# A transformer layer on one core: the third stage's first product from three float32r products, and its statistics over two tiles at once

### What does this kernel compute?

```python
def _L0_ffn_ref(x, W_base, b_base, A_s, B_s, A_r, B_r, W_router, b_router):
    base_out = jax.lax.stop_gradient(jnp.einsum('bsd,df->bsf', x, W_base) + b_base)
    shared_out = jnp.einsum('bsr,rf->bsf', jnp.einsum('bsd,dr->bsr', x, A_s), B_s)
    gates = jax.nn.softmax(jnp.einsum('bsd,de->bse', x, W_router) + b_router, axis=-1)
    topk_w, topk_i = jax.lax.top_k(gates, TOP_K)
    w_per_e = jnp.sum(topk_w[..., None] * jax.nn.one_hot(topk_i, E, dtype=x.dtype), axis=2)
    h = jnp.einsum('bsd,edr->bser', x, A_r)
    hw = h * w_per_e[..., None]
    routed_out = jnp.einsum('bser,erf->bsf', hw, B_r)
    return base_out + shared_out + routed_out

x = L0_attn_x
x = x + _L0_attn_ref(_layernorm(x, axis=-1), ...)   # 16 heads, 4 key heads, rope, then W_out
x = x + _L0_ffn_ref(_layernorm(x, axis=-1), ...)
```

### Which lines change?

The first product of the third stage, a float32 product of `xhat_t` and `wf`, becomes the sum of three float32r products: high half by high half, high by low, and low by high. ScalarE rounds a set to its high half `xt_h` in a second copy out of PSUM, and GpSimd subtracts that from `xhat_t` to get `xt_l`; the weights are split once, late in the attention, on the same two engines. The halves lie in buffers of queries and keys that the attention no longer reads. The statistics of a set's two tiles, before two `bn_stats` and two `bn_aggr`, become one `bn_stats` that reads the tiles interleaved, so that its even and odd elements are the two tiles; the variance and the mean are taken directly from its six numbers, with the division by the count in the instruction that adds epsilon.

```diff
+        set_stats = sb("set_stats", [P, 2, 6])
...
+        wf_h, wf_l = (a.rearrange("p (c n) -> p c n", n=NF) for a in (
+            k3[2][:, 0:DC * NF], q3[4][:, :, :].rearrange("p h t -> p (h t)")[:, 0:DC * NF]))
+        xt_h, xt_l = (q3[e][:, :, :].rearrange("p q (f c n) -> p q f c n", f=FSET, c=DC) for e in range(2))
...
-        def set_statistics(dve, k, q, u):
-            slot = FSET * q + u
-            nc.vector.bn_stats(stats[:, slot, :], xs[:, FSET * k + u, :]).then_inc(c_norm, 1)
-
-        def set_aggregate(dve, k, q, u):
-            slot = FSET * q + u
-            if not isinstance(k, int) or k >= 2:
-
-                dve.wait_ge(c_xhat, FSET * (k - 2) + u + 1)
-            dve.wait_ge(c_norm, 2 * FSET * k + FSET + u)
-            dve.sem_inc(apart, 1)
-            nc.vector.bn_aggr(moments[:, slot, :], stats[:, slot, :]).then_inc(c_norm, 1)
+        def set_statistics(dve, k, q):
+
+            if k >= 2:
+
+                dve.wait_ge(c_xhat, FSET * (k - 1))
+            nc.vector.bn_stats(set_stats[:, q, :],
+                               xs[:, FSET * k:FSET * (k + 1), :].rearrange("p t d -> p d t")).then_inc(c_norm, 1)
 
         def set_variance(dve, k, q):
             slots = slice(FSET * q, FSET * (q + 1))
-            dve.wait_ge(c_norm, 2 * FSET * (k + 1))
-            nc.vector.tensor_scalar(var_eps[:, slots], moments[:, slots, 1], EPS, None,
-                                    ALU.add).then_inc(c_var, 1)
+            dve.wait_ge(c_norm, k + 1)
+            nc.vector.tensor_scalar(var_eps[:, slots], set_stats[:, q, :].rearrange("p (t k) -> p t k", k=3)[:, :, 2],
+                                    1.0 / D, EPS, ALU.mult, ALU.add).then_inc(c_var, 1)
...
             act.wait_ge(c_ff, FREE + k - 1)
-            nc.scalar.copy(xhat_t[:, FSET * q:FSET * (q + 1)].rearrange("p f c n -> p (f c n)"),
-                           ps[:, bank_cxt, :]).then_inc(c_xts, 1)
+            bank = ps[:, bank_cxt, :].rearrange("p (f c n) -> p f c n", f=FSET, c=DC)
+            nc.scalar.copy(xt_h[:, q], bank)
+            nc.scalar.copy(xhat_t[:, FSET * q:FSET * (q + 1)], bank).then_inc(c_xts, 1)
+
+        def set_low(pool, k, q):
+
+
+            pool.wait_ge(c_xts, FREE + k + 1)
+            nc.gpsimd.tensor_tensor(xt_l[:, q], xhat_t[:, FSET * q:FSET * (q + 1)], xt_h[:, q],
+                                    ALU.subtract).then_inc(c_xtl, 1)
...
+                    if n == UNITS - 14:
+                        pool.wait_ge(c_wf_high, 1)
+                        nc.gpsimd.tensor_tensor(wf_l, wf[:, :, :], wf_h, ALU.subtract).then_inc(c_wf_low, 1)
+                    if n in (UNITS - 5, UNITS - 1):
+                        k = (n - UNITS + 5) // 4
+                        set_low(pool, k, k)
...
+                    if n == UNITS - 15:
+
+                        nc.scalar.copy(wf_h, wf[:, :, :]).then_inc(c_wf_high, 1)
...
                 def step(k, q):
+                    if real(k + 2):
+                        set_low(pool, k + 2, q)
                     if real(k + 4):
                         set_rstd(pool, k + 4, q)
...
-                    if real(k + 4):
-                        set_statistics(dve, k + 4, q, 0)
...
                     if real(k + 4):
-                        set_statistics(dve, k + 4, q, 1)
+                        set_statistics(dve, k + 4, q)
...
-                    if real(k + 4):
-                        set_aggregate(dve, k + 4, q, 0)
-                        set_aggregate(dve, k + 4, q, 1)
...
-                    pe.wait_ge(c_xts, FREE + k + 1)
+                    if k == 0:
+                        pe.wait_ge(c_wf_low, 1)
+                    pe.wait_ge(c_xtl, k + 1)
                     for u in range(FSET):
                         if k >= ff_sets:
                             pe.wait_ge(c_y, FSET * (FREE + k - ff_sets) + u + 1)
                         for c in range(DC):
-                            mm = nc.tensor.matmul(paths(k, u)[:, 0:NF],
-                                                  xhat_t[:, FSET * q + u, c, :],
-                                                  wf[:, c, :], start=(c == 0), stop=(c == DC - 1))
+                            for i, (a, w) in enumerate(((xt_h, wf_h), (xt_h, wf_l), (xt_l, wf_h))):
+                                mm = nc.tensor.matmul(paths(k, u)[:, 0:NF], a[:, q, u, c, :], w[:, c, :],
+                                                      start=(c == 0 and i == 0), stop=(c == DC - 1 and i == 2))
                     mm.then_inc(c_ff, 1)
```

More of the change, by code:

```diff
@@ L566, in layer_kernel @@
         c_xts = sem("c_xts")
+        c_xtl = sem("c_xtl")
+        c_wf_high = sem("c_wf_high")
+        c_wf_low = sem("c_wf_low")
         c_ff = sem("c_ff")
@@ L620, in set_rstd @@
             pool.wait_ge(c_minus, k + 1)
-            nc.gpsimd.tensor_tensor(centre[:, slots], moments[:, slots, 0], minus[:, slots],
+            nc.gpsimd.tensor_tensor(centre[:, slots], set_stats[:, q, :].rearrange("p (t k) -> p t k", k=3)[:, :, 1],
+                                    minus[:, slots],
                                     ALU.mult).then_inc(c_rstd, 1)
@@ L1088, in _ @@
                         k = (n - UNITS + 16) // 4
[L1089 to L1092, removed]
+                        set_statistics(dve, k, k % 2)
                         set_variance(dve, k, k % 2)
```

### What does the profiler show before the change?

One profiled execution on the slowest core, in us unless ns is written; L12 is line 12 of the kernel. 1 busy time (PEld: TensorE's weight loads), 2 busy tenths in 40 slices (PEclk: granted clock), 3 DMA queues, 4 the chain that ended last, 5 costly groups with the idle time before them and its releaser, 6 DMA issues. The chain is left out here.

```text
span 1218.1 us, 19812 instructions
## 1 busy us (share of the span) xinstructions
PE 1170.5 (96%) x5824; PEld 497.3 (41%) x5824; DVE 848.7 (70%) x1347; ACT 994.8 (82%) x2101; POOL 815.1 (67%) x907
## 2 busy tenths in 40 slices
PE   7994989999999999999999999999999999999997
PEld 5862223333333333333333333333333333333664
DVE  6877666777777777777777777777777777773586
ACT  4654888998899899898989899999899998897342
POOL 6770898777777777777777777777777777778220
PEclk9995999999999999999999999999999999999998
DMA  8565211112121111111121212221222222100011
GB/s 263 191 196 157 55 39 50 50 50 50 50 49 50 48 49 49 47 45 41 43 48 47 50 50 51 50 50 50 50 50 51 50 50 50 37 3 2 18 61 61
DMA packets 64763, 74.58 MB, mean 61 GB/s; under 512 B 25761, under 2 KB 39826, under 8 KB 64658
## 3 DMA queue, kind: packets, MB, share of 16 engines
q1 hardware_dynamic: 64098, 72.54, 22.1%
q10 hardware_dynamic: 560, 0.79, 0.2%
HBM read 53.36 MB, written 19.92 MB: 60 GB/s over the span
## 5 line engine op out<-in xcount | busy, mean ns | idle before, releaser
L1046 DVE TENSOR_REDUCE negm<-ps 128x1 f32<-128x1024 f32 x512 | 625.2, 1223 | 285.9 <-PE ps L838 285.9
L767 POOL TENSOR_TENSOR key_sums<-key_sums,probs 128x512 f32<-128x512 f32 x384 | 490.4, 1277 | 218.7 <-ACT probs L1008 208.4
L1008 ACT ACTIVATE probs<-ps 128x512 f32<-128x512 f32 x1024 | 558.1, 603 | 75.9 <-PE ps L853 70.7
L867 PE MATMUL ps<-probs,vg 128*64 128x512 f32 x2048 | 550.3, 616 | 1.0 <-ACT probs L1008 0.8
L958 ACT ACTIVATE ps<-ps,negm 128x1024 f32<-128x1024 f32 x256 | 279.5, 1092 | 13.0 <-DVE negm L1046 13.0
L838 PE MATMUL ps<-k,q 48*128 48x512 f32 x1024 | 258.0, 504 | 19.0 <-ACT ps L958 15.6
L838 PEld LDWEIGHTS ps<-k,q 48*128 48x128 f32 x1024 | 97.0, 187 | 427.4 <-issue 245.7
L853 PE MATMUL ps<-q,k 50*128 50x512 f32 x1024 | 208.8, 403 | 3.2 <-ACT probs L1008 2.4
L867 PEld LDWEIGHTS ps<-probs,vg 128*64 128x64 f32 x2048 | 107.1, 135 | 159.1 <-ACT probs L1008 93.3
L764 POOL TENSOR_TENSOR key_sums<-probs 128x512 f32<-128x512 f32 x64 | 81.4, 1272 | 53.9 <-ACT probs L1008 53.9
L853 PEld LDWEIGHTS ps<-q,k 50*128 50x128 f32 x1024 | 97.3, 186 | 25.7 <-ACT probs L1008 16.7
(11 more groups left out here) (86 smaller groups left out, 889.1 us busy)
## 6 DMA issues: line engine op xcount, KB each, us to landing
q<-qk_parts SPq DMA_DIRECT2D x384, 64.0 KB, 2.8
qk_parts<-parts_t SPq DMA_DIRECT2D x16, 512.0 KB, 4.3
k<-qk_parts SPq DMA_DIRECT2D x64, 128.0 KB
vg<-v_rows SPq DMA_DIRECT2D x32, 256.0 KB, 8.2
v_rows<-v_out SPq DMA_DIRECT2D x8, 512.0 KB, 5.3
k<-qk_parts SPq DMA_DIRECT2D x64, 64.0 KB
q<-shift_rows SPq DMA_DIRECT2D x256, 2.0 KB
out_dram<-v_out SPq DMA_DIRECT2D x16, 256.0 KB, 2.2
```

The costliest lines, as they stand in the source:

```text
L767: nc.gpsimd.tensor_tensor(total, total, new, ALU.add).then_inc(b_sum, 1)
L867: mm = nc.tensor.matmul(ps[h * DV:(h + 1) * DV, bank_ctx, :], vg[pb // 2 % KRING][:, kt, :], probs[:, n % RING, h, :], start=(kt == 0), st ...
L1008: nc.scalar.activation(probs[:, n % RING, h, :], ps[:, bank_scores(n, h), :], ACT.Exp).then_inc(b_exp2, 1)
L1046: nc.vector.tensor_reduce(negm[:, pb % 4, j % TPB:j % TPB + 1], ps[:, bank:bank + 2, :], AX.XY, ALU.max, negate=True).then_inc(b_max, 1)
```

### What were the times without the change?

| | |
|---|---|
| median of 3 runs | 1219.9 us (1218.48 to 1220.12) |
| profiled execution | 1219.9 us, span 1218.1 us |
| busy in the span: PE, DVE, ACT, POOL | 1170.5, 848.7, 994.8, 815.1 us |
| granted TensorE clock | 0.984 |
| stretch 1144.72 to 1179 us (third stage), 34.28 us: PE, DVE, ACT, POOL busy | 33.85, 29.36, 16.32, 9.54 us |
| stretch 1120 to 1125 us (end of the attention), 5 us: PE, DVE, ACT, POOL busy | 4.21, 1.57, 4.65, 4.48 us |
| stretch 1125 to 1130 us, 5 us: the same | 3.06, 0.69, 0.80, 2.72 us |

### What was expected?

TensorE was taken to set the pace over most of the third stage, VectorE close behind; 6.4 us from some 15 sets plus 0.5 us for the first less 1.5 us lost gives 5.4 us: 1214.5 us, range 1212.3 to 1217.6 us.

### What happened to the run time?

Slower: a run takes 1.3% more time than it did.

With the change the kernel takes 1236.6 us (1235.7 to 1237.3) against 1220.0 us; the ratio is 1.0133, with a 95% interval of 1.012 to 1.0146. It is slower by about 16 us. The profiled execution has a span of 1234.3 us.

The account below looks back on a forecast made before the run.

Parts of the forecast that it names:

- fit into idle time within the stage: Third stage: ScalarE's extra copy and GpSimd's 128x512 difference were to fit into idle time, with no cost counted.
- The end of the attention: GpSimd's differences of weights and first tiles go ahead of its key sums, where TensorE waited 1.94 us; 1.5 us lost.
- TensorE's saving: Third stage's first product: twelve float32r products take 2.0 to 2.1 us instead of 2.52; TensorE at about 3.95 us a set.
- The lower of the two figures given for one product: Third stage: 374 float32r columns take 0.167 us if about 0.01 us is fixed, at most 0.175 us in proportion.
- VectorE's saving: Third-stage statistics: one 0.7 us instruction for two of 0.417, two aggregations gone; 0.3 us less a set, to 3.9 us.
- The step without the hold: Third stage: 4.0 us a set around the engines' ring, 0.4 to 0.45 us less in some 15 sets, 6.4 us.
- the first set: Start of the third stage: VectorE waits for nothing but the product there, giving about 0.5 us more.
- the 6.9 us that had been counted ahead of the loss: Third stage: the gains of 6.4 us from some 15 sets and 0.5 us from the first, before 1.5 us lost.

### Why the forecast of 1214.5 us was wrong

**The cause of the measured outcome.** The change was to gain 5.4 us and lost 16 us, mainly because GpSimd's new difference of two 128x512 arrays in each step of the third stage holds up VectorE (15.3 us), and also because its difference of the weights delays the end of the attention (4.8 us). In each of the 14 steps with such a difference an elementwise instruction of VectorE with both inputs in SBUF fell into the time of the difference and did not end before it: the comparison of the gates (`above`) took 0.890 us on average instead of 0.228 us, 1.13 us in most sets. Most steps took 5.05 us, where a step took 4.38 us on average before. With these differences alone taken out of the third stage, the comparison took 0.232 us, a step 4.15 us, and the kernel 1221.3 us instead of 1236.6 us. A difference that nothing reads, put into the unchanged kernel, did the same to another instruction (0.786 us instead of 0.167 us) and made that kernel slower by a factor of 1.0054 (1.0033 to 1.0075), though no engine waited for its result. A smaller part of the 15.3 us came with TensorE's clock: between 1150 and 1160 us, where the first holds left TensorE busy for 2.69 of 5 us, the granted clock was 0.81 and 0.84 and one step took 6.08 us. Before, and without the differences, it was 1.00 there.

The Trainium skill says this in "SBUF — State Buffer", section "Who interferes with whom": a VectorE instruction with two SBUF inputs contends with a GpSimd instruction that reads SBUF. Of the pair of SBUF ports that the two engines share it says that whoever issues first has it for the whole instruction, while the other fully blocks. The traces agree for GpSimd's 128x512 differences: the held instructions end 0.02 to 0.16 us after them, and a sum with one input in PSUM, issued 0.05 us after a difference had begun, kept its 0.42 us. They don't agree for GpSimd's power on 128x2, 0.69 us by its record: a comparison with two SBUF inputs that began 0.05 us after it took its usual 0.22 us. The runs show the hold and what ends it; that the ports are its reason is the page's statement and was not tested apart.

**The step that failed: the 128x512 difference "fit into idle time within the stage".** The forecast put its price at nothing, because GpSimd had idle time there. GpSimd did have it, and TensorE did not wait for the result; but the difference held up VectorE, and in the third stage it cost 15.3 us. The trace before already had the sign of it, at the end of the attention (timeline; start, us, what):

```profile
1104.45 2.70 POOL L767 TENSOR_TENSOR key_sums<-key_sums,probs 128x512 f32<-128x512 f32 x2
...
1106.32 0.86 DVE L600 TENSOR_SCALAR var_eps<-moments 128x2 f32<-128x2 f32 x1
```

Adding a constant to two numbers per partition took 0.86 us here, and 0.17 us in the third stage, where GpSimd did nothing of that size. It has a single input in SBUF and was held all the same: it ended at 1107.18 us, 0.03 us after GpSimd's two key sums. One group with a minimum of 169 ns and a maximum of 900 ns was the hint to ask what else ran at the time.

**The end of the attention: 1.5 us were counted, 4.5 to 6.5 us were lost.** This term was sized from a wait seen at the very end, TensorE's 1.94 us for GpSimd's key sums. GpSimd sits in a chain there: its key sums free the buffers of the probabilities, and its product goes ahead of ScalarE's context copy, behind which ScalarE's next probabilities are queued. The difference of the weights, 1.78 us, made TensorE wait 1.30 us, and after that the granted clock was 0.72 and 0.60 over two stretches of 5 us that had 1.00 before. The products of one unit with the values, 1.08 us at the full clock, took 1.97 us there: the lower of the two levels, 1.2 GHz. Without this difference the kernel took 1231.8 us, 4.8 us less, and the clock in these stretches was 1.00. It stayed at 1.00 also in an execution with the difference and the same code up to there, after a wait of 1.31 us; that one lost 4.5 us ahead of the third stage and not 6.5 us, so the clock's part is an estimate of 2.1 us.

**TensorE's saving: right.** Twelve float32r products of 374 columns were forecast at 2.0 to 2.1 us in place of 2.52 us, in proportion from products of 256 columns; they took 2.07 us. (The lower of the two figures given for one product, 0.167 us, does not come out of a spacing of 0.12 us with 0.01 us of it fixed, which gives 0.171 us; 0.173 us was measured.)

**VectorE's saving: forecast 0.3 us a set, measured 0.12 us.** The statistics alone in the unchanged kernel took VectorE's set from 4.11 to 3.99 us. The one long statistics instruction took 0.69 us, as estimated. But the two short ones and the aggregations had stood between instructions that depend on each other, where VectorE would have waited anyway: with them gone it waits 0.28 us for ScalarE's exponential, and the long instruction stands in one gap instead of two. In the changed kernel without any difference nothing was left even of this: VectorE's set took 4.05 to 4.13 us from the third set on, not the 3.9 us of the forecast.

**The step without the hold: forecast 4.0 us, measured 4.15 us.** TensorE's parts were 0.47, 0.44, 1.13 and 2.08 us. The first of them, the two transposes of `hw`, was forecast to stay, and grew with a later `hw`: it was ready only 0.04 us before the products ahead of the transposes ended. In two steps of the kernel before it was ready 0.19 and 0.30 us before, and the transposes added 0.33 and 0.22 us. The forecast also read the step before too long, 4.45 us from one pair of products: from the first `hw` to the sixteenth, 15 steps, the kernel before took 65.7 us, 4.38 us a step. With every difference gone, so that only what was forecast as gain remains, the same took 62.3 us. So the steps gained 3.4 us and not 6.4 us; the first set gave 0.55 us, where 0.5 us had been forecast. The whole kernel then took 0.9971 (0.9958 to 0.9985) of the time before, or 3.5 us less (2.0 us between the medians), and not the 6.9 us that had been counted ahead of the loss.

**The sum of what was measured.** By the medians, taking the differences of the data out of the third stage gave back 15.3 us, and taking out the difference of the weights 4.8 us, which is 20.1 us; taking out all of them, with the two differences of the first tiles, gave back 18.0 us. So the parts don't add up exactly. The runs are separate, and the intervals of their ratios reach 1.6 to 2.6 us to either side. The loss of 16.6 us is these 18.0 us less the 1.4 us by which the median without any difference lies under the 1220.0 us of the kernel before.

### What carries over to other kernels?

Work that went to an idle GpSimd was not free for VectorE here: list VectorE's instructions with two SBUF inputs in the same stretch (and its `tensor_scalar`, which was held here with one), and count for each step the time that one of them may be held, up to the length of GpSimd's instruction. A group in the profile whose longest instruction is several times its shortest, at one shape, can be a sign of such a hold, and the timeline at the longest one tells of what. Before merging short instructions on an engine that works through a chain of dependent ones, see which gaps they fill.

### What did the runs show of the hardware that wasn't expected?

- VectorE's products and comparisons of two SBUF inputs, and a `tensor_scalar` on 128x2, were held to about the end of GpSimd's 128x512 instructions (0.89 us instead of 0.228, 0.786 instead of 0.167, 0.86 instead of 0.17 us). A `bn_stats` of 128x512 with its one input in SBUF ran at its 0.70 us beside one.
- GpSimd's power on 128x2, whose record is 0.69 us long, did not hold VectorE: a comparison that began 0.05 us after it took 0.22 us.
- The interleaved `bn_stats` over two tiles, with a stride between neighbouring elements, took 0.696 us for 512 elements a partition, against 0.417 us for 256 in a row.
